# Last stage's start-up moved into the turns before it

### Which function is being tuned?

```python
def _layernorm(x, axis=-1, eps=1e-05):
    m = jnp.mean(x, axis=axis, keepdims=True)
    v = jnp.var(x, axis=axis, keepdims=True)
    return (x - m) / jnp.sqrt(v + eps)

    def _L1_ffn_ref(x, W_r, W_k, W_v, mu_r, mu_k):
            x_prev = jnp.concatenate([jnp.zeros((B, 1, C), x.dtype), x[:, :-1, :]], axis=1)
            xr = mu_r * x + (1.0 - mu_r) * x_prev
            xk = mu_k * x + (1.0 - mu_k) * x_prev
            r = jax.nn.sigmoid(jnp.einsum('btc,dc->btd', xr, W_r))
            k = jnp.einsum('btc,dc->btd', xk, W_k)
            k_act = jnp.square(jax.nn.relu(k))
            out = r * jnp.einsum('btc,dc->btd', k_act, W_v)
...
    x = x + jnp.tanh(g_xattn[1]) * _L1_xattn_ref(_layernorm(x, axis=-1), ctx_1024, ctx_1024, mask_BxS2_ik0, L1_xattn_Wq, L1_xattn_bq, L1_xattn_Wk, L1_xattn_bk, L1_xattn_Wv, L1_xattn_bv, L1_xattn_Wo, L1_xattn_bo)
    x = x + jnp.tanh(g_ffn[1]) * _L1_ffn_ref(_layernorm(x, axis=-1), L1_ffn_W_r, L1_ffn_W_k, L1_ffn_W_v, L1_ffn_mu_r, L1_ffn_mu_k)
```

### What does the change do?

The load of batch 0's tokens for the last stage is issued in the attention's next-to-last turn, and its statistics, variance, power and normalisation are done in that turn (the normalisation ahead of that turn's last output tile). In the attention's last turn the r mixes and the low parts of the second weight (`wr`) are done by VectorE, one chunk behind each output tile, where the low parts stood on GpSimd and the mixes behind all tiles. The high and low parts of the third weight (`wv`) move from that turn into turn 0 of the last stage. In every turn of the last stage the r mixes of chunks 2 and 3 come behind the first output tile in VectorE's stream, where they came ahead of it. Two tiles swap their places, VectorE's and ScalarE's turn 0 stand outside the loop of the last stage, and VectorE's last two turns outside that of the attention.

```diff
--- before.py
+++ after.py
@@ -66,7 +66,7 @@
                 ("e_xc0", (0, 16 * KB), "a1_xth a1_xtl"), ("e_w1", (0, 8 * KB), "a1_qh")]
 FFN_ROOMS = [("a1_wqh", (0, 16 * KB), "f_wh0 f_wl0"), ("a1_pr", (0, 16 * KB), "f_wh1 f_wl1"),
              ("a1_rp", (0, 32 * KB), "f_x4"), ("a1_xn", (0, 8 * KB), "f_mix"), ("a1_permb", (0, 8 * KB), "f_xn"),
-             ("a1_x", (2 * X_SPAN, 8 * KB), "f_dif"), ("a1_x", (X_SPAN, 8 * KB), "f_xmkh"),
+             ("a1_x", (X_SPAN, 8 * KB), "f_dif"), ("a1_x", (2 * X_SPAN, 8 * KB), "f_xmkh"),
              ("a1_xth", (-32, 16 * KB + 32), "f_xt f_xmkl"), ("a1_qh", (0, 8 * KB), "f_xmrh"),
              ("a1_ql", (0, 8 * KB), "f_xmrl"), ("a1_bc", (0, 16 * KB), "f_wh2 f_wl2"),
              ("a1_woh", (0, 16 * KB), "f_kh f_kl"), ("a1_ath", (0, 8 * KB), "f_th"), ("a1_atl", (0, 8 * KB), "f_ka f_kk"),
@@ -629,6 +629,7 @@
 
     last_turn = lambda i: isinstance(i, int) and i == B - 1
     first_turn = lambda i: isinstance(i, int) and i == 0
+    next_to_last = lambda i: isinstance(i, int) and i == B - 2
     prior = lambda i: None if first_turn(i) else i - 1
     ahead_by = lambda i, n: not isinstance(i, int) or i < B - n
 
@@ -897,11 +898,13 @@
                 sp.wait_ge(chosen_st, 16 * (B - 2))
                 sp.wait_ge(x_st, 16 * (B - 3))
                 after[0].load_ahead(sp, 0)
+            if merge and next_to_last(i):
+                sp.wait_ge(full["t"], TB.n(i, "merge", 0) + 1)
+                after[0].load_x(sp, 0)
             if merge and last:
                 for k, uses in WV:
                     sp.wait_ge(full[k], uses.n(B - 2, "q", 1) + 1)
                 sp.wait_ge(x_st, 16 * (B - 2))
-                after[0].load_x(sp, 0)
                 after[0].load_constants(sp)
                 after[0].load_weight(sp, 0)
                 sp.wait_ge(full["v"], V.n(i, "pv", 3) + 1)
@@ -1025,11 +1028,12 @@
                 pool.wait_ge(normed, NT * (i + 2))
                 if ahead_by(i, 2):
                     add_experts_bias(i + 2, (0, 1))
+                if next_to_last(i):
+                    after[0].power(pool, 0)
             if merge and last:
                 for k, uses in WV:
                     pool.wait_ge(full[k], uses.n(B - 2, "q", 1) + 1)
                 after[0].first_token(pool)
-                after[0].power(pool, 0)
                 after[0].mixes_low(pool, 0, 0)
             if merge and first_turn(i):
                 low_parts(pool, 1)
@@ -1044,7 +1048,6 @@
                 add_bias(i + 1)
             if merge and last:
                 after[0].low_parts(pool, 0)
-                after[0].low_parts(pool, 1)
                 after[0].mixes_low(pool, 0, 1)
             if merge and not last:
                 pool.wait_ge(full["m"], M.n(i, "sum", 0) + 1)
@@ -1131,6 +1134,7 @@
                 second_norm(i, (0, 1))
             if merge and last:
                 after[0].transposed(act, None, (2, 3))
+                act.wait_ge(x_st, 16 * (B - 1))
                 after[0].mixes_high(act, 0, 0, (0, 1))
             for h in range(12, 16):
                 exp(h)
@@ -1169,7 +1173,6 @@
                 after[0].tanh_gate(act)
                 after[0].high_parts(act, 1)
                 after[0].mixes_high(act, 0, 1)
-                after[0].high_parts(act, 2)
 
         def behind(act, p):
 
@@ -1397,11 +1400,11 @@
                     for q in (2, 3):
                         front.written(dve, q)
                 apply(xs[:, place_of(j)], j)
+                if next_to_last(i):
+                    after[0].stats_first(dve)
                 turned_low(i, j, range(C))
             else:
-                dve.wait_ge(x_st, 16 * (B - 1))
-                dve.wait_ge(bo_added, NT * B)
-                after[0].norm_first(dve)
+                dve.wait_ge(x_st, 16 * (B - 2))
                 after[0].mixes_first(dve, 0)
             dve.wait_ge(full["m"], M.n(i, "sum", 0) + 1)
             steps.link(dve.reciprocal(rs[:, :], bank["m"][:, 0:TQ]))
@@ -1410,6 +1413,8 @@
                                      op0=ALU.mult, op1=ALU.add).then_inc(free["m"], 1)
             if route and ahead_by(i, 3):
                 later_variance(i)
+            if merge and next_to_last(i):
+                after[0].variance_first(dve)
             if tail:
                 choose(steps, i)
             if not last:
@@ -1429,6 +1434,9 @@
                 maxima(i, 2)
             for t in range(NT):
                 k, uses = WV[t % 2]
+                if merge and next_to_last(i) and t == NT - 1:
+                    dve.wait_ge(bo_added, NT * B)
+                    after[0].norm_first(dve)
                 dve.wait_ge(full[k], uses.n(i, "o", t // 2) + 1)
                 if t == 0:
                     if merge:
@@ -1445,14 +1453,14 @@
                     ins = statistics(steps, xs[:, place_of(i)], t)
                 if t == 0 and not last:
                     maxima(i, 3)
+                if merge and last:
+                    after[0].mixes_first(dve, 1, (t,))
+                    after[0].low_parts(dve, 1, (t,))
             if route:
                 variance(steps, i, ins)
-            elif last:
-                after[0].mixes_first(dve, 1)
-                after[0].low_parts(dve, 2)
 
         dve.wait_ge(const, 4)
-        turns(dve, turn, 3 if route else 1)
+        turns(dve, turn, 3 if route else 2)
         if route:
             steps = Steps(dve, dchain, BEFORE + FIRST + TURN * (B - 1))
             apply(xs[:, place_of(B - 1)], B - 1)
@@ -2149,8 +2157,8 @@
         for c in range(C):
             act.activation(wh[i][:, c], raws[i][:, c], ACT.Copy).then_inc(w_hi[i], 1)
 
-    def low_parts(eng, i):
-        for c in range(C):
+    def low_parts(eng, i, chunks=range(C)):
+        for c in chunks:
             eng.wait_ge(w_hi[i], c + 1)
             eng.tensor_tensor(wl[i][:, c], raws[i][:, c], f(wh[i][:, c]), ALU.subtract).then_inc(w_lo[i], 1)
 
@@ -2188,24 +2196,28 @@
             act.wait_ge(mixed[a], C * j + c + 1)
             act.activation(xm[a][0][:, c], mix[:, a, c % 2], ACT.Copy).then_inc(mix_hi[a], 1)
 
-    def norm(dve, steps, x, j):
+    def statistics(dve, steps, x):
         steps.count(dve.memset(mark[:, :], 0.0))
         for t in range(NT):
             ins = dve.bn_stats(stats[:, t, :], x[:, t, :])
         steps.link(ins)
+
+    def variance(dve, steps):
         steps.count(dve.memset(mark[:, :], 0.0))
         for t in range(NT):
             ins = dve.bn_aggr(mv[:, t, :], stats[:, t, :])
         steps.link(ins)
         dve.tensor_scalar(ve[:, :], mv[:, :, 1], EPS, None, ALU.add).then_inc(ve_done, 1)
+
+    def normalise(dve, x, j):
         dve.wait_ge(rstd_done, j + 1)
         for t in range(NT):
             dve.tensor_scalar(xn[:, t, :], x[:, t, :], mv[:, t, 0:1], rstd[:, t:t + 1], ALU.subtract, ALU.mult)\
                .then_inc(xn_done, 1)
 
-    def mixes(dve, steps, i, j, a):
-
-        for c in range(C):
+    def mixes(dve, steps, i, j, a, chunks=range(C)):
+
+        for c in chunks:
             if a == 0:
                 k, use = turned(i, c)
                 dve.wait_ge(free[k], use + 1)
@@ -2215,16 +2227,21 @@
             dve.scalar_tensor_tensor(out=mix[:, a, c % 2], in0=dif[:, c], scalar=mu[:, a, c:c + 1],
                                      in1=xt[:, c, 0:T], op0=ALU.mult, op1=ALU.add).then_inc(mixed[a], 1)
 
+    def stats_first(dve):
+        dve.wait_ge(x_in, 16)
+        statistics(dve, Steps(dve, dchain), x4[:, 0])
+
+    def variance_first(dve):
+        variance(dve, Steps(dve, dchain, 2))
+
     def norm_first(dve):
-
-        dve.wait_ge(x_in, 16)
-        norm(dve, Steps(dve, dchain), x4[:, 0], 0)
-
-    def mixes_first(dve, a):
+        normalise(dve, x4[:, 0], 0)
+
+    def mixes_first(dve, a, chunks=range(C)):
         if a == 0:
             dve.wait_ge(c_in, 48)
             dve.wait_ge(const, 1)
-        mixes(dve, Steps(dve, dchain, LN_STEPS), None, 0, a)
+        mixes(dve, Steps(dve, dchain, LN_STEPS), None, 0, a, chunks)
 
     def transposes(pe, i, chunks=range(C)):
         pe.wait_ge(xn_done, NT * (1 if i is None else i + 2))
@@ -2291,6 +2308,8 @@
                 high(m)
             if not last_turn(i):
                 transposed(act, i)
+                if isinstance(i, int) and i == 0:
+                    high_parts(act, 2)
                 mixes_high(act, i + 1, 0, (0, 1))
             for t in range(NT):
                 act.wait_ge(full[f"f_r{t % 2}"], 2 * i + t // 2 + 1)
@@ -2303,7 +2322,8 @@
             if not last_turn(i):
                 mixes_high(act, i + 1, 1)
 
-        with act.Fori(0, B - 1) as i:
+        turn(0)
+        with act.Fori(1, B - 1) as i:
             turn(i)
         turn(B - 1)
 
@@ -2317,16 +2337,20 @@
             steps = Steps(dve, dchain, BEFORE + TURN * i)
             if not last_turn(i):
                 dve.wait_ge(x_in, 16 * (i + 2))
-                norm(dve, steps, x4[:, (i + 1) % 4], i + 1)
```

(16 more changed lines are left out.)

### Where does the old version spend its time?

How to read it: one execution, slowest core, us unless ns; L and a number is a source line. 1 busy time by engine, 2 the same in 40 slices (tenths; PEclk the granted TensorE clock), 3 DMA queues, 4 the chain that set the end, 5 groups by cost and what they waited for, 6 DMA issues and landing times.

```text
span 1380.6 us, 28175 instructions
## 1 busy us (share of the span) xinstructions
PE 1269.6 (92%) x10584; PEld 910.4 (66%) x10584; DVE 889.7 (64%) x1562; ACT 569.7 (41%) x1033; POOL 555.2 (40%) x458
## 2 busy tenths in 40 slices
PE   6998999999999789886989999999986899999997
PEld 5775777777777667422446766776664677777776
DVE  6964776777666446554546766766654677777762
ACT  3345445443444355452452343335324333333331
POOL 3221652355321100000338866786334544544440
PEclk9999999999999889998999999999996999999999
DMA  9856245422423485999892564356113111111100
GB/s 340 222 177 242 81 144 175 155 73 89 143 90 93 175 236 176 384 396 337 340 342 80 182 211 145 107 171 211 52 62 122 61 61 61 54 40 58 61 30 31
DMA packets 126228, 214.35 MB, mean 155 GB/s; under 512 B 27209, under 2 KB 48201, under 8 KB 122059
## 3 DMA queue, kind: packets, MB, share of 16 engines
q1 hardware_dynamic: 126155, 213.35, 45.8%
HBM read 130.44 MB, written 82.88 MB: 155 GB/s over the span
## 4 chain that ended last, share of the span: by engine, by line
PE 73%; DVE 8%; ACT 6%; issue 4%; DMA 4%; SPq 2%; POOL 2%; DVEq 0%; ACTq 0%; POOLq 0%
PE b L154 11%; PE b L156 11%; PE b L155 11%; PE b L1543 5%; PE b L1722 5%; PE b L1724 4%; PE b L1723 4%; PE b L1515 4%; PE b L1644 3%; PE b L2000 3%; DVE f_mix L2215 3%; PE b L1652 3%; PE b L2033 2%; ACT a_pr L1113 2%; PE b L1563 2%
## 5 line engine op out<-in xcount | busy, mean ns | idle before, releaser
L1113 ACT ACTIVATE a_pr<-b 120x512 f32<-120x512 f32 x256 | 132.2, 604 | 89.4 <-PE b L1543 89.4
L1303 DVE TENSOR_REDUCE a_mx<-b 128x4 f32<-128x480 f32 x256 | 151.9, 651 | 8.2 <-PE b L1515 8.1
L1000 POOL TENSOR_TENSOR a_rp<-a_rp,a_b2s 128x512 f32<-128x512 f32 x96 | 120.4, 1294 | 23.3 <-DMA a_rp<-s_rp 23.3
L1038 POOL TENSOR_TENSOR a_atl<-a_pvs,a_ath 128x512 fp32r<-128x512 f32 x64 | 80.8, 1294 | 95.9 <-ACT a_ath L1156 95.8
L1722 PE MATMUL b<-a_woh,a_ath 128*128 128x512 f32 x256 | 106.3, 415 | 5.0 <-POOL a_atl L1038 5.0
L154 PE MATMUL b<-a_xth,a_wqh 128*128 128x512 f32 x256 | 104.6, 409 | 0.3 <-DVE a_xtl L1278 0.3
L1724 PE MATMUL b<-a_woh,a_atl 128*128 128x512 f32 x256 | 102.8, 401 | 0.0
L1723 PE MATMUL b<-a_wol,a_ath 128*128 128x512 f32 x256 | 102.7, 401 | 0.0
L1441 DVE SCALAR_TENSOR_TENSOR a_x<-b,a_gate,a_x 128x512 f32 (+1 forms) x64 | 47.8, 747 | 84.9 <-PE b L1724 84.9
L156 PE MATMUL b<-a_xth,a_wql 128*128 128x512 f32 x256 | 101.8, 398 | 0.0
L155 PE MATMUL b<-a_xtl,a_wqh 128*128 128x512 f32 x256 | 101.8, 398 | 0.0
(11 more groups left out here) (234 smaller groups left out, 3162.8 us busy)
## 6 DMA issues: line engine op xcount, KB each, us to landing
a_rp<-s_rp SPq DMA_DIRECT2D x128, 256.0 KB, 4.6
s_x<-a_x SPq DMA_DIRECT2D x16, 1024.0 KB, 4.2
s_rp<-e_chosen SPq DMA_DIRECT2D x16, 1024.0 KB, 7.9
s_rp<-e_xc SPq DMA_DIRECT2D x16, 1024.0 KB, 7.9
a_xr<-in_x_t SPq DMA_DIRECT2D x8, 1024.0 KB, 6.4
a_x<-in_x SPq DMA_DIRECT2D x8, 1024.0 KB, 9.8
s_xn<-a_xn SPq DMA_DIRECT2D x8, 1024.0 KB, 4.7
e_xc<-s_xn SPq DMA_DIRECT2D x16, 512.0 KB, 6.5
```

Source lines behind the costliest of these rows:

```text
L1000: pool.tensor_tensor(rp[:, t, a], rp[:, t, a], b2s[:, :], ALU.add).then_inc(rp_biased, 1)
L1113: act.activation(pr[:, h % RING, :], bank[k][0:S2, :], ACT.Exp, scale=SCALE)\
L1303: dve.tensor_reduce(mx[:, t, :, r], bank[k][:, 0:HJ * S2].rearrange("p (a s) -> p a s", a=HJ), AX.X, ALU.max).then_inc(free[k], 1)
```

### How long did it take before?

| | before |
|---|---|
| median of 3 runs | 1376.86 us (1376.0 to 1382.62) |
| profiled execution | 1382.33 us, span 1380.6 us |
| busy in the span | PE 1269.6 (92%), DVE 889.7 (64%), ACT 569.7 (41%), POOL 555.2 (40%) |
| 1000 to 1020 us | PE busy 20.00 of 20, granted clock 1.00 |
| 1020 to 1040 us | PE busy 9.49 of 20, granted clock 0.86 |
| 1040 to 1050 us | PE busy 7.63 of 10, granted clock 0.60 |
| 1060 to 1070 us | PE busy 7.45 of 10, granted clock 0.57 |
| 1080 to 1090 us | PE busy 6.34 of 10, granted clock 0.83 |
| 1120 to 1150 us | PE busy 29.89 of 30, granted clock 1.00 |

### What was expected?

TensorE was taken to set the time almost everywhere (92% busy), except in the attention's last turn, where it waits. Terms 14 + 7 - 2 + 3 - 0.5 = 21.5 us gave 1355 us, range 1346 to 1364.

### Did it help?

New time over old: 0.9834, so faster.

The kernel with the change takes 1356.21 us (median of 4 runs, 1353.71 to 1358.51), against 1378.82 us (median of 4 runs, 1376.0 to 1382.62) for the kernel before, run beside it: ratio 0.9834, interval 0.9808 to 0.986. The medians differ by 22.6 us, and the nearest two runs by 17.5 (1376.0 - 1358.51).

What follows compares the result with a forecast made beforehand.

Steps and rivals of the forecast that it cites:

- The start-up term: Attention's last turn: tokens normed a turn earlier end the 12.9 us wait; projection starts 15.5 us sooner, 14 counted.
- the deduction of 1.5 us: Attention's last turn: the projection was expected 15.5 us sooner, of which the prediction counted only 14.
- The next-to-last turn: Next-to-last attention turn: 5 us of added VectorE work, expected in its idle time, costs about 0.5 us.
- The last stage's first turn: Waits of 3.7 and 2.3 us go, fewer slow matmuls: 7 us gained; later wv rounding gives 1 to 3 back.
- Every turn of the last stage: First output no longer behind the last r mixes: 0.5 us in each of seven turns, 3.3 us.
- the named wait of 0.5 us: Last stage's turns: TensorE's third v tile waits 0.5 us for the bank that VectorE reads behind the r mixes.

### Why was the prediction right?

The forecast was 1355 us and the kernel takes 1356.21; the forecast gain was 21.5 us, and the medians differ by 22.6. The main cause is that the last stage's first tokens are loaded and normed a turn sooner. Before, TensorE stood still for 12.9 us in the attention's last turn until they were normed, and ran at a lowered clock behind that. With this part of the change made alone, the kernel takes 1363.52 us, and the stretch from the store of the next-to-last turn to the first output projection matmul falls from 35.05 to 19.53 us; the whole change brings it to 19.63. That is 15.5 of the 25.2 us that the profiled execution gains behind that store. The load is the larger part: with the load early but the norm left in the last turn the stretch is 25.06 us, so the load is worth 10.0 us and the norm 5.4. The terms as the profiled pair measures them come to 25.0 us, 3.5 more than the forecast sum, so that the time came within 1.2 us of the forecast is in part luck.

- The start-up term. The forecast had VectorE's mixes start about 5.5 us behind the store, when the small loads have landed, the second transposes no longer wait behind the stall, and the projection 15.5 us sooner, of which it counted 14. The mixes start 5.6 us behind the store, released by the last small load (16.7 before); the second transposes start 5.7 us behind it (21.5 before), and the projection comes 15.4 us sooner, with another 0.4 us up to the first k matmul. The mechanism was right in its parts; the deduction of 1.5 us was not needed. A part of it that the forecast did not name is TensorE's clock: between the first and the second transposes it was busy all the time in both kernels, for 6.59 us at a granted clock of 0.57 before and 4.03 us at 1.00 after, 2.6 of the 15.4 us.
- The next-to-last turn. Forecast 0.5 us for VectorE's added 5 us; measured 0.2 (45.12 to 45.34). Even this is not VectorE's work: with the norm taken out of that turn again and only the load left there, the turn takes 45.33 us. The norm cost nothing, as it fell into an idle time of 3.35 us ahead of the last output tile; where the 0.2 come from is open.
- The last stage's first turn. Forecast 7 us gained and 1 to 3 lost, 5 net; measured 4.9 net (47.55 to 42.62). The waits for ScalarE's read of the first product (3.7) and for the next batch's norm (2.3) are gone, and a new wait of 1.9 us for the low parts of `wv` came, as forecast; two for ScalarE's read of the r product (`f_th`), 1.0 us together, were not forecast. The reason given for the first, that ScalarE no longer rounds `wv` before it reads the first product, is only one of two causes, and this is the step that failed. With `wv` rounded there again and all else kept, that wait is 0.5 us, not 3.7; with the r mixes (and the low parts of `wr`) put behind the output tiles again and `wv` left moved, it is 1.6. Each of the two edits takes away most of the wait, the spread mixes 3.2 us and the moved rounding 2.1, and what they take overlaps. The forecast got the sum since it had both in it. Beside the other parts the moved rounding saves little idle time: with it undone TensorE is idle for 3.6 us of this stretch against 3.0, because waits of 3.1 us for the norm and 0.5 for the first product take the place of those for the weight (1.9) and for `f_th` (1.0).
- Luck in that term. The 4.9 us include a loss that the forecast did not have: in the kernel after the granted clock fell in this turn (0.96 over the stretch). With the norm put back in the attention's last turn, which leaves the code of this turn and its new waits as they are, the granted clock was 1.00 and the stretch took 40.73 us, 6.8 less than before. So the net of 5 was met with the clock's loss in it, and is 2 us too low without.
- Why the wait of 1.9 us for the low parts of `wv` is there: VectorE's four low parts took 4.73 us in all, and the same operation takes 0.68 us when nothing runs beside it.

The rows of VectorE, GpSimd and TensorE in the kernel after's first turn of the last stage:

```profile
1080.12 4.73 DVE L2163 TENSOR_TENSOR f_wl<-f_raw,f_wh 128x512 fp32r<-128x512 f32 x4
...
1079.56 3.54 POOL L2185 TENSOR_TENSOR f_xmkl<-f_mix,f_xmkh 128x512 fp32r<-128x512 f32 x2 [1.29 <-ACT f_xmkh L2197]
...
1084.98 0.49 PE L154 MATMUL b<-f_wh,f_kh 128*128 128x512 f32 x1 [1.91 <-DVE f_wl L2163]
```

GpSimd's two subtractions run from 1079.56 to 1083.10 beside them. The Trainium skill, "GPSIMD Engine Reference", in the table of section 1, has the two engines share their access to SBUF, with contention when VectorE's instruction has two SBUF inputs, as this one has (`f_raw`, `f_wh`). The trace agrees: the pair takes 3.54 us on GpSimd where two such operations alone take 2.52 at 1086.26, and both engines are slower side by side. The 1.9 us wait is smaller than the 4.73 - 4 x 0.68 = 2.0 us that VectorE lost, so without the overlap it would be near zero; no run took the overlap away, so this is worked out and not shown.

- Every turn of the last stage. Forecast 0.5 us in each of seven turns, 3.3 us, because the first output no longer stands behind the last r mixes; measured 0.72 a turn (36.22 to 35.50) and 4.5 from the first `out` store to the end. With this order alone undone a turn takes 36.25 us and the part behind the store 4.4 us more. The measured gain is about a third larger than the forecast: the term was read from the named wait of 0.5 us, but the gap in TensorE's stream is 0.87 us from one matmul to the next where 0.23 is the pace, and the one behind it starts 0.34 us later instead of 0.23. 0.64 and 0.11 make 0.75, which is what the turn loses with the order undone (36.25 - 35.50).

The median gains 22.6 us and the part behind the store 25.2 in the profiled pair. The pair as a whole differs by 28.7, 3.7 of it ahead of everything that the change touches. The runs behind the medians cannot be cut in this way, so where the remaining difference lies is not shown; the time ahead of the change varies by more than that from one execution to the next (last section).

### What carries over to other kernels?

When one stage's start-up stands in the last turn of the stage before, look first for what its first consumer waits for at the in-order head, and move the load and the short chain behind it to a turn whose engines have idle time; here two separate steps (10.0 us of load, 5.4 us of norm, each with what TensorE lost at a lowered clock behind the wait) lay in series and both had to move. A wait can have two causes in one in-order stream, as here the moved rounding and the spread mixes: undo each alone before one is credited, and compare TensorE's idle time as well as the length of the stretch. Price a gap from the starts of the instructions around it, not only from the wait that the trace names.

### What did the runs show that was not expected?

The time up to the store of the turn before the next-to-last, which no kernel here changes, differs between the seven profiled executions by 7.4 us: 975.90, 978.67, 979.47, 980.44, 980.49, 982.38 and 983.31 us. That is a third of the gain measured. The turn behind it takes 45.12 us in the kernel before and 45.32 to 45.34 in all others, so what varies is in the earlier part of the kernel; its cause was not looked for. Medians of four runs carry it, stretches cut inside a trace don't.

Four kernels have the same 1.9 us wait for the low parts of `wv` in the last stage's first turn. Over the stretch around it the granted clock was 0.96 in two of them (the kernel after, and the one with all r mixes ahead of the first output) and 1.00 in the other two (the norm put back, and the r mixes behind the output tiles). Windows of the kernel after (window, length, then busy time and count for PE, PEld, DVE, ACT and POOL, the granted clock, DMA share, GB/s):

```profile
1070.00:1084.00 14.00, 12.03 (x52) 8.89 (x50) 13.30 (x13) 8.27 (x16) 8.53 (x6) 1.00 0.21 74
1084.00:1099.00 15.00, 14.02 (x54) 11.21 (x55) 8.88 (x14) 2.53 (x4) 5.52 (x4) 0.89 0.00 0
```

The same places in the kernel with the norm back in the last turn:

```profile
1081.00:1094.00 13.00, 11.15 (x46) 8.11 (x44) 12.86 (x13) 7.64 (x15) 7.57 (x5) 1.00 0.17 62
1094.00:1108.00 14.00, 12.97 (x56) 10.49 (x57) 9.68 (x14) 2.53 (x4) 5.54 (x4) 1.00 0.00 0
```

TensorE was busy 12.03 of 14 us and 11.15 of 13 ahead of it, much alike. In the kernel after, these are the starts of every third matmul of the v product behind the wait:

```profile
1085.78 0.40 PE L154 MATMUL b<-f_wh,f_kh 128*128 128x512 f32 x1
1086.57 0.63 PE L154 MATMUL b<-f_wh,f_kh 128*128 128x512 f32 x1
1087.85 0.63 PE L154 MATMUL b<-f_wh,f_kh 128*128 128x512 f32 x1
1089.13 0.63 PE L154 MATMUL b<-f_wh,f_kh 128*128 128x512 f32 x1
1090.13 0.40 PE L154 MATMUL b<-f_wh,f_kh 128*128 128x512 f32 x1
```

They stand 0.79, 1.28, 1.28 and 1.00 us apart instead of 0.70, in all 1.6 us lost: by an estimate from these gaps, TensorE ran for about 3 us at the lower level, 1.2 GHz instead of 2.4. The other kernel has 0.70 all through and a first turn 1.9 us shorter (40.73 against 42.62), though it has the same two new waits (1.9 and 1.0). The Trainium skill, "TensorE: Matmul & The Clock Gate", section "What's actually happening", says that the number of slow matmuls at the start of one and the same kernel differs from run to run. No run here shows one kernel in both ways, but two kernels with alike work and waits do differ. So 1 to 2 us of a stretch of TensorE are not evidence for one cause or another unless the clock of the stretch is read too.
